# Two expert stages reordered: one more block of upward products ahead, values formed half a block ahead, residual additions behind the scatter

**Profile.** One profiled execution on the slowest core, in us unless ns is written; L12 is line 12 of the kernel. 1 busy time (PEld: TensorE's weight loads), 2 busy tenths in 40 slices (PEclk: granted clock), 3 DMA queues, 4 the chain that ended last, 5 costly groups with the idle time before them and its releaser, 6 DMA issues. The chain is left out here.

```text
span 959.8 us, 17014 instructions
## 1 busy us (share of the span) xinstructions
PE 787.7 (82%) x5267; PEld 708.9 (74%) x5267; DVE 636.3 (66%) x1242; ACT 429.1 (45%) x1009; POOL 442.7 (46%) x407
## 2 busy tenths in 40 slices
PE   4316899999996519999999997059976899999996
PEld 3114788888885419999999996038865788888886
DVE  7995575665654509999999996656766644444444
ACT  4904555555553125555555553157863222222220
POOL 0064753443443265656565663831223355555554
PEclk9756999999999559999999998558986999999999
DMA  5014000000001555777777771300001111111111
GB/s 183 0 33 139 1 1 1 0 0 0 0 0 40 213 202 160 223 200 217 212 210 214 207 218 31 109 1 1 0 1 46 38 45 49 49 44 49 41 35 44
DMA packets 43764, 78.21 MB, mean 81 GB/s; under 512 B 6224, under 2 KB 23760, under 8 KB 43728
## 3 DMA queue, kind: packets, MB, share of 16 engines
q1 hardware_dynamic: 37280, 68.98, 24.1%
q10 hardware_dynamic: 4912, 4.59, 1.4%
q0 software_dynamic: 1536, 4.20, 1.3%
HBM read 66.74 MB, written 11.01 MB: 81 GB/s over the span
## 5 line engine op out<-in xcount | busy, mean ns | idle before, releaser
L84 POOL TENSOR_TENSOR c_w_lo<-c_w,c_w_hi 128x512 fp32r<-128x512 f32 x105 | 139.0, 1325 | 98.5 <-ACT c_w_hi L968 97.2
L91 PE MATMUL gu_ps<-xT_hi,c_w_hi 128*128 128x256 f32 x420 | 121.4, 289 | 1.4 <-DVE xT_lo L84 1.4
L92 PE MATMUL gu_ps<-xT_lo,c_w_hi 128*128 128x256 f32 x420 | 120.0, 286 | 0.0
L93 PE MATMUL gu_ps<-xT_hi,c_w_lo 128*128 128x256 f32 x420 | 120.0, 286 | 0.0
L84 DVE TENSOR_TENSOR c_w_lo<-c_w,c_w_hi 128x256 fp32r<-128x256 f32 x105 | 101.2, 964 | 3.1 <-ACT c_w_hi L968 3.1
L1905 DVE TENSOR_TENSOR e_gated<-e_ring,e_silu 128x512 f32<-128x512 f32 x48 | 33.1, 691 | 104.0 <-PE e_ring L93 103.9
L1744 ACT ACTIVATE e_silu<-e_ring 128x512 f32<-128x512 f32 x48 | 28.7, 599 | 146.1 <-PE e_ring L93 146.1
L84 POOL TENSOR_TENSOR e_h_lo<-e_hid,e_h_hi 128x512 fp32r<-128x512 f32 x48 | 63.0, 1313 | 64.5 <-DVE e_h_hi L1970 64.5
L968 ACT ACTIVATE c_w_hi<-c_w 128x768 fp32r<-128x768 f32 x105 | 88.0, 840 | 9.1 <-ACT ys L977 9.1
L91 PEld LDWEIGHTS gu_ps<-xT_hi,c_w_hi 128*128 128x128 f32 x420 | 81.9, 195 | 1.8 <-DVE xT_lo L84 1.8
L988 ACT ACTIVATE silu<-gu_ps 128x256 f32<-128x256 f32 x105 | 40.1, 382 | 95.5 <-PE gu_ps L93 95.5
(11 more groups left out here) (298 smaller groups left out, 2335.2 us busy)
## 6 DMA issues: line engine op xcount, KB each, us to landing
c_w<-in_pack SPq DMA_DIRECT2D x105, 384.0 KB, 3.6
up_in<-in_up SPq DMA_DIRECT2D x24, 256.0 KB, 2.6
x_slots<-zeros SPq DMA_DIRECT2D x4, 960.0 KB, 7.9
xs<-x_slots SPq DMA_DIRECT2D x15, 256.0 KB, 3.4
y_slots<-ys ACTq DMA_DIRECT2D x15, 256.0 KB, 3.7
down_in<-in_down SPq DMA_DIRECT2D x24, 128.0 KB, 2.0
w_stage<-in_wo SPq DMA_DIRECT2D x4, 512.0 KB, 4.3
x<-in_x SPq DMA_DIRECT2D x2, 512.0 KB, 4.9
```

Of the source, the lines that this page charges most:

```text
L84: return eng.tensor_tensor(out, x, high.bitcast(fp32), ALU.subtract)
L91: pe.matmul(out, sh, mh, start=first, stop=False, skip_group_check=True)
L92: pe.matmul(out, sh, ml, start=False, stop=False, skip_group_check=True)
L93: return pe.matmul(out, sl, mh, start=False, stop=last, skip_group_check=True)
```

**Timings so far.**

| what | before |
| --- | --- |
| median of 3 runs | 961.45 us (961.13 to 964.0) |
| profiled execution, its own time | 961.58 us |
| its span in the trace | 959.8 us |
| TensorE matmuls busy | 787.7 us (82%) |
| VectorE busy | 636.3 us (66%) |
| GpSimd busy | 442.7 us (46%) |
| ScalarE busy | 429.1 us (45%) |
| routed experts, from first to last tile load | 351.8 to 558.9 us and after |
| dense experts | from about 730 us to the end |

**Reference program.**

```python
# layer 0, routed experts: 8 experts of width 896, two per token
ht = rmsnorm(x, ff_ln_w).reshape(-1, 256)
top_vals, top_idx = jax.lax.top_k(ht @ gate_w, 2)
gates = jax.nn.softmax(top_vals, axis=-1)
for e in range(8):
    we = jnp.sum(gates * (top_idx == e), axis=-1)
    out = out + we[:, None] * (jax.nn.silu(ht @ w1[e]) * (ht @ w3[e]) @ w2[e])
x = x + (out + residual)          # residual is the attention output added before

# layer 1, dense experts: 32 experts of width 96, every expert on every token
probs = jax.nn.softmax(y @ gate_weight.T)
topv, topi = jax.lax.top_k(probs, 8)          # normalized, thresholded at 0.05, normalized again
for w_gu, w_d, c_e in experts:
    g, u = jnp.split(y @ w_gu.T, 2, axis=-1)
    acc = acc + (jax.nn.silu(g) * u) @ w_d.T * c_e[:, None]
```

**Modification.** In the dense stage three blocks of `up` come first instead of two (`BEHIND`). The rounded values and their low halves have four buffers each instead of two, and `hide` of block n+1 stands where `hide` of block n stood, so that each half is formed one block's round ahead of its `down`. The two gates of block 1 move into the chain of routing operations, ahead of `combine`; the first `hide`s and the gates of block 2 come right behind it. In the routed stage GpSimd's eight residual additions stand behind the 16 indirect writes.

```diff
+                for b in range(B):   # routed stage, GpSimd: now behind the loop of indirect_dma_start
+                    pool.tensor_tensor(k.x1[:, b, :], k.x1[:, b, :], k.xa[:, b, :], ALU.add).then_inc(base_done, 1)
...
-BEHIND = 2
+BEHIND = 3
...
-        gated = [m.sb(f"e_gated{i}", [P, 512]) for i in range(2 * BEHIND)]
+        gated = [m.sb(f"e_gated{i}", [P, 512]) for i in range(4)]
-        h_hi = [m.sb(f"e_h_hi{i}", [P, 512], f32r) for i in range(2)]
-        h_lo = [m.sb(f"e_h_lo{i}", [P, 512], f32r) for i in range(2)]
+        h_hi = [m.sb(f"e_h_hi{i}", [P, 512], f32r) for i in range(4)]
+        h_lo = [m.sb(f"e_h_lo{i}", [P, 512], f32r) for i in range(4)]
...
                 silus(0, 0, 1)
+                round_up(2, 0)
                 silus(1, 1, 0)
                 round_down(0, 0)
                 silus(1, 1, 1)
-                round_up(2, 0)
+                round_up(3, 1)
+                silus(2, 0, 0)
+                silus(2, 0, 1)
...
                         if upward(blk + BEHIND):
-                            up(blk + BEHIND, par, h)
+                            up(blk + BEHIND, 1 - par, h)
                         down(blk, par, h, first, last)
...
                 def work(blk, par):                      # GpSimd
-                    split_h(blk, 0)
                     if upward(blk + 1):
+                        split_h(blk + 1, 1 - par, 0)
                         split_down(blk + 1, 1 - par)
-                    split_h(blk, 1)
+                        split_h(blk + 1, 1 - par, 1)
                     if upward(blk + BEHIND + 1):
-                        split_up(blk + BEHIND + 1, 1 - par)
+                        split_up(blk + BEHIND + 1, par)
...
                 then(dve.tensor_tensor(active[:, :, :], active[:, :, :], fallback[:, :, :], ALU.max))
+                gate(1, 1, 0)
                 then(dve.tensor_tensor(weight[:, :, :], probs[:, :, :], active[:, :, :], ALU.mult))
...
                 then(dve.reciprocal(row["winv"][:, :], row["wsum"][:, :]))
+                gate(1, 1, 1)
                 dve.tensor_tensor(combine[:, :, :, :], ...).then_inc(combined, 1)
-                gate(1, 1, 0)
-                gate(1, 1, 1)
...
-                    wait_past(dve, added, n - 1)
-                    dve.tensor_copy(h_hi[h][:, :], hid[h][:, :]).then_inc(hi_done, 1)
+                    wait_past(dve, added, n - 3)
+                    dve.tensor_copy(h_hi[2 * par + h][:, :], hid[h][:, :]).then_inc(hi_done, 1)
+                for h in range(2):
+                    hide(0, 0, h)
+                    gate(2, 0, h)
                 def work(blk, par):                      # VectorE
                     for h in range(2):
-                        hide(blk, par, h)
+                        if upward(blk + 1):
+                            hide(blk + 1, 1 - par, h)
                         if upward(blk + BEHIND):
-                            gate(blk + BEHIND, par, h)
+                            gate(blk + BEHIND, 1 - par, h)
```

More of the change, by code:

```diff
@@ L1103, in _ @@
                 pool.tensor_tensor(rrms[:, :], mean_sq[:, :], power[:, :], ALU.pow).then_inc(rms_step, 1)
-                for b in range(B):
-                    pool.tensor_tensor(k.x1[:, b, :], k.x1[:, b, :], k.xa[:, b, :], ALU.add).then_inc(base_done, 1)
                 pool.wait_ge(slots_clear, 64)
@@ L1689, in rest @@
         def rest(eng, step):
-            with eng.Fori(1, BLOCKS // 2 - 1) as i:
+            with eng.Fori(1, BLOCKS // 2 - 2) as i:
                 for r in range(2):
                     step(2 * i + r, r)
-            for r in range(2):
-                step(BLOCKS - 2 + r, r)
+            for blk in range(BLOCKS - 4, BLOCKS):
+                step(blk, blk % 2)
         def upward(blk):
@@ L1717, in load @@
                     if upward(blk + BEHIND):
-                        load_up(blk + BEHIND, par)
+                        load_up(blk + BEHIND, 1 - par)
                 blocks(load_up)
+                load_up(2, 0)
                 blocks(load)
@@ L1766, in work @@
                     if upward(blk + BEHIND):
-                        silus(blk + BEHIND, par, 0)
+                        silus(blk + BEHIND, 1 - par, 0)
                     if upward(blk + 1):
@@ L1770, in work @@
                     if upward(blk + BEHIND):
-                        silus(blk + BEHIND, par, 1)
+                        silus(blk + BEHIND, 1 - par, 1)
                     if upward(blk + BEHIND + 1):
-                        round_up(blk + BEHIND + 1, 1 - par)
+                        round_up(blk + BEHIND + 1, par)
                 blocks(work)
[L1776 to L1780, removed]
+                rest(act, work)
             @block.tensor
@@ L1823, in down @@
                         rows = slice(P * j, P * (j + 1))
-                        t = products(pe, acc[2 * h + j // 2][:, j % 2, :], (h_hi[h][:, rows], h_lo[h][:, rows]),
+                        t = products(pe, acc[2 * h + j // 2][:, j % 2, :], (h_hi[2 * par + h][:, rows], h_lo[2 * par + h][:, rows]),
                                      (down_hi[par][:, :], down_lo[par][:, :]),
@@ L1865, in split_down, with split_h @@
                     low(pool, down_lo[par][:, :], down_in[par][:, :], down_hi[par][:, :]).then_inc(down_lo_done, 1)
-                def split_h(blk, h):
+                def split_h(blk, par, h):
                     pool.wait_ge(hi_done, 2 * blk + h + 1)
-                    low(pool, h_lo[h][:, :], hid[h][:, :], h_hi[h][:, :]).then_inc(lo_done, 1)
+                    low(pool, h_lo[2 * par + h][:, :], hid[h][:, :], h_hi[2 * par + h][:, :]).then_inc(lo_done, 1)
                 split_up(0, 0)
                 split_up(1, 1)
+                split_up(2, 0)
                 split_down(0, 0)
-                split_up(2, 0)
+                split_up(3, 1)
+                split_h(0, 0, 0)
+                split_h(0, 0, 1)
                 def work(blk, par):
-                    split_h(blk, 0)
                     if upward(blk + 1):
+                        split_h(blk + 1, 1 - par, 0)
                         split_down(blk + 1, 1 - par)
-                    split_h(blk, 1)
+                        split_h(blk + 1, 1 - par, 1)
                     if upward(blk + BEHIND + 1):
-                        split_up(blk + BEHIND + 1, 1 - par)
+                        split_up(blk + BEHIND + 1, par)
                 blocks(work)
[L1885 to L1889, removed]
+                rest(pool, work)
             @block.vector
```

**Effect.** Change in run time: -0.5%.

| | before | after |
| --- | --- | --- |
| median, 20 runs each | 962.38 us (957.54 to 965.6) | 956.81 us (955.41 to 961.87) |
| ratio | | 0.995, 95% interval 0.9938 to 0.9962 |
| profiled execution, its own time | 961.58 us | 955.41 us |
| its span in the trace | 959.8 us | 953.6 us |

The kernel became 0.5% faster by the ratio, about 5 us (5.6 us between the medians), and not by the 9.5 us that were forecast. The time after lies above the top of the range, 956.0 us. The profiled execution of after is the fastest of its 20.

What follows compares the result with a forecast made beforehand. TensorE was taken to bound the dense loop, leaving gains at its edges and in the routed stage. Front edge 4.0, back edge 4.0 and routed stage 1.5 us sum to 9.5 us: predicted 952.0 us, range 948.5 to 956.0.

Steps and rivals of the forecast that it cites:

- The dense stage: Dense expert loop: gains only at its two edges, front and back, 8.0 us forecast in all.
- The loop is bound by TensorE: Dense expert loop: TensorE sets the pace, busy without a hole from 800 to 920 us, blocks starting 8.48 us apart.
- The front edge: Dense loop's start: a third leading block fills TensorE's 2.71 us hole and slow products go, less a ring wait; 4.0 us.
- the new wait for the ring of PSUM buffers: Dense loop's start: a new ring wait, charged 0.4 us against the front edge's gain.
- The back edge: Dense loop's end: TensorE's waits and slow products, 4.6 us, of which 4.0 kept because GpSimd's splits limit the downward products.
- The routed stage: Routed experts: scalings without GpSimd's additions beside them, less a charge for the delayed weight split; net 1.5 us.
- The scalings: Routed stage: VectorE's eight scalings, 5.49 us beside the additions, need 3.3 us alone; scatter 2.1 us sooner.
- The additions behind the scatter: Routed stage: the moved additions, about 5.8 us, hold back the first weight split; charged 0.6 us.
- The forecast of slower: Dense loop: a value formed ahead of the gate costs each of some 20 passes 1.1 us; about 974 us, chance 0.03.

**Why the prediction was half wrong.**

The main cause of the measured outcome: about 4 us of the gain come from the routed stage, where VectorE's eight scalings no longer run beside GpSimd's eight additions. With the additions moved alone the kernel took 958.17 us against 962.28, ratio 0.9959; with the additions left ahead of the scatter but held until the scalings were done it took 958.49 us. The dense stage, forecast at 8.0 us, gave 2.4 us when it alone was changed (959.93 us, ratio 0.9974), because its new order made TensorE wait in the loop's second round. With one of GpSimd's splits moved forward in that order, and nothing else altered, the whole change took 953.38 us, ratio 0.9901.

**The loop is bound by TensorE: right.** The rounds start 8.48 us apart after as before (802.36, 810.84 and 819.32 in the chain of waits), and TensorE waits for nothing there from 800 us to the last upward product.

**The front edge, forecast at 4.0 us: the step that failed.** The prediction had the third leading block fill TensorE's hole and the loop run in step from its first round, but for 0.4 us. The first half was right: the third block ended at 753.2, 2.1 us later than the routing weights (751.1), and no idling was left ahead of the small products; the new wait for the ring of PSUM buffers, charged at 0.4 us, was 0.20. The second was not. "Values half a block ahead" means that the first round has to form two blocks' values instead of one. VectorE delivered a half per 2.38 us, GpSimd took them in order, and the split of block 4's upward weights stood behind the fourth half in GpSimd's order. TensorE stood still for 2.70 us, and the 12 products behind it took 4.46 us (766.69 to 771.15) where 12 take 2.74 us at full pace: 1.7 us more. That is 4.4 us, all that the edge had been forecast to give. With the split of block 4's upward weights moved ahead of two others in that one round, the wait and the slow products vanished and the ratio to the kernel before went from 0.995 to 0.9901: 4.7 us, give or take 2.

The size of the edge was also read from one trace. There TensorE idled 2.71 us and then ran at half pace. In the traces of the two kernels that change the routed stage alone it idled 1.08 us and ran at full pace at once: 1.1 us is what the edge held there.

**The back edge, forecast at 4.0 us: right; its size was 2.8 us beside one trace and 3.7 us beside two others.** From the first downward product behind the last upward one to the last product of all, 942.77 to 955.0 us, 12.2 us, the kernel before did five halves. After, it did seven, from 936.38 to 948.7, 12.3 us. The two more are worth 2 x 1.44 us, so the gain is 2.8 us. In the traces of the two kernels that change the routed stage alone the five halves took 13.2 us, with more products at half pace; beside them the gain is 3.7 us. GpSimd limits it, as forecast: with 1.3 to 1.7 us for the split of each half and 0.9 us for that of each block of downward weights it falls behind TensorE's 1.44 us a half, and TensorE waits 1.6 us in all.

**The routed stage, forecast at 1.5 us: mis-sized, and it is the larger part.** The scalings gave 2.2 us (5.49 to 3.30), as forecast at 2.1. Two terms were off. The additions behind the scatter were charged 0.6 us and cost 0.15 at most: the first tile's turned and split copy was ready no sooner (350.53) than the first split of the weights. And the gate's 32 products, which the prediction left at their length, went from 6.83 to 3.73 us. Behind scalings 0.87 us apart TensorE idled 0.18 us ahead of each of four pairs of transposes; behind scalings 0.40 us apart its 16 transposes ran without a hole. The granted clock was 0.50 through the gate's products in the first case and 0.96 in the second. That was so, with 0.92 to 0.96, in three of the four traces with fast scalings. In the fourth, that of the kernel with one split moved forward, the transposes ran without a hole too, but the clock stayed at 0.50 and the products took 6.83 us; why is not shown. So 2.2 us came in all four traces and 3 us more in three of them, and the gain of about 4 us over the runs lies between.

The Trainium skill, page "SBUF — State Buffer", section "SBUF: two separate sides", says that a VectorE operation with two SBUF inputs and a GpSimd operation that reads SBUF exclude each other on a shared pair of ports, for the whole of an instruction. The rows agree that they get in each other's way: a scaling took 0.89 us (median) beside the additions and 0.48 without, an addition 0.81 and 0.72. Whether one always waits for the whole of the other they don't show: beside each other one scaling and one addition started in every 0.87 us, in turns, and alone scalings start 0.40 us apart and additions 0.68, which makes 1.08 us for one of each.

The Trainium skill, page "TensorE: Matmul & The Clock Gate", section "What's actually happening" of Part 1, says that the number of products that run slowly before the clock rises varies from run to run of one kernel. The rows agree: the same 32 gate products of the dense stage took 4.10 us at a granted clock of 0.87 in one trace and 6.87 us at 0.50 in another with the same code for them.

**The forecast of slower** (a wait of 1.1 us for the ring in each of some 20 passes): not seen. The ring was waited for once, for 0.20 us, and the wait of 2.70 us, which came once too, was for another thing.

What stays open: the dense stage's share is 2.4 us by 12 runs (1.3 to 3.8 by its interval), while by single traces, from its first long operation (`e_rstd`) to the end, the dense stage took 230.0 us before, 232.0 us after, and 232.2 us in both kernels that change the routed stage alone. Beside the one with the additions moved, the changed kernel gains 3.7 us behind its last upward product and loses 3.4 us ahead of it (214.7 us against 214.2, with two halves, 2.9 us, less to do). One trace of six, that of the kernel before, has 4.10 us for the dense stage's gate products, and the other five have 6.87 or 6.88; how often the short form comes was not counted over the runs.

**What to carry to other kernels.**

Running further ahead in a pipeline can cost a catch-up in the first round, 4.4 us here: list, engine by engine and in program order, what the first two rounds have to do more than a steady one, and look at what stands last in that order. A hole in one trace may be particular to that execution, as 2.71 and 1.08 us for the same code show; look at what ran ahead of it, before its length is put into a sum. An operation that nobody waits for still costs when it runs beside one that somebody waits for: move it to where the other engine is idle; the two places tried here came to the same (958.17 and 958.49 us).

**What the runs showed of the hardware.**

What a wait of TensorE costs behind itself differed. Behind the wait of 2.70 us in the changed kernel the products came 0.43 us apart instead of 0.23 from the first one on, until about 770.1 us (granted clock 0.54). At the back edge of the kernel before, a wait of 2.20 us was followed by products at half pace at once; in the trace with the additions alone moved, the same wait of 2.20 us was followed by full pace at first, and by slower products from about 941.8 us, so that with another wait of 0.64 us in between the products came 0.21 us apart until 948.5 us. Behind a wait of 1.08 us at the loop's start, with the dense stage unchanged, and behind those of 0.32 and 1.29 us at the back edge of the changed kernel the pace stayed full.
